# Four graph stages on one core: the walks over 52 batches written out batch by batch in place of hardware loops

### What is the reference?

```python
# x: [3125, 256], src, dst: [50000], D = 256, H = 8, DK = 32
agg = segment_sum(x[src], dst)                    # layer 0 and layer 1
...
def ga_layer(h, src, dst, Wq, Wk, Wv, Wo, g, b):  # twice, in layer 2
    q, k, v = ((h @ w).reshape(n, H, DK) for w in (Wq, Wk, Wv))
    e = sum(q[dst] * k[src], axis=-1) / sqrt(DK)
    a = exp(e - segment_max(e, dst)[dst])
    alpha = a / (segment_sum(a, dst)[dst] + 1e-9)
    agg = segment_sum(v[src] * alpha[:, :, None], dst)
    return layer_norm(agg.reshape(n, H * DV) @ Wo + h, g, b)
...
neighbor_sums = segment_sum(z[src2], dst2)        # layer 3, edges both ways
```

### What was edited?

`each_batch` calls the same `step` for the same batches in the same order, with a Python integer as the batch number every time, and it takes the place of `over_batches` in eight walks: TensorE, ScalarE, VectorE and SyncE of `aggregate` (called twice), and the same four of `attend` (called twice). Addresses and semaphore values that were worked out in registers from the loop variable are constants now. The conditions `in_loop(i) or i >= n` come out the same way. The loads of bins and accumulator places from tables in SBUF (`places`) stay.

```diff
+def each_batch(eng, step, lag=0):
+
+    for i in range(NBATCH + lag):
+        step(i, i % SLOTS)
...
@@ aggregate
-            over_batches(pe, step)
+            each_batch(pe, step)
...
-            over_batches(act, step, last=True)
+            each_batch(act, step)
...
-            over_batches(dve, step, last=True)
+            each_batch(dve, step)
...
-            over_batches(sp, step)
+            each_batch(sp, step)
...
@@ attend
-            over_batches(sp, step, lag=1)
+            each_batch(sp, step, lag=1)
...
-            over_batches(pe, step, lag=3)
+            each_batch(pe, step, lag=3)
...
-            over_batches(act, step, lag=3)
+            each_batch(act, step, lag=3)
...
-            over_batches(dve, step, lag=3)
+            each_batch(dve, step, lag=3)
```

### What did one profiled run look like?

How to read it: one execution, slowest core, us unless ns; L and a number is a source line. 1 busy time by engine, 2 the same in 40 slices (tenths; PEclk the granted TensorE clock), 3 DMA queues, 4 the chain that set the end, 5 groups by cost and what they waited for, 6 DMA issues and landing times. The chain is left out here.

```text
span 3887.8 us, 72004 instructions
## 1 busy us (share of the span) xinstructions
PE 3064.0 (79%) x15504; PEld 2002.7 (52%) x15505; DVE 2879.3 (74%) x7298; ACT 1877.0 (48%) x4622; POOL 1761.1 (45%) x1766
## 2 busy tenths in 40 slices
PE   3788888668888873778788887688888787769797
PEld 2444444334444452655555555465555555459644
DVE  5677777767777737279899888739898898842366
ACT  2577777567777732254444443244444444223201
POOL 3677777477777700165555552025555455100000
PEclk8899999889999996899999999689999999889899
DMA  5576766256666600276666663046666666110272
GB/s 135 166 220 218 220 215 213 85 183 214 216 219 218 220 33 30 94 208 181 176 187 185 180 186 108 19 153 183 181 189 179 177 189 176 55 32 18 97 291 98
DMA packets 295653, 616.74 MB, mean 159 GB/s; under 512 B 122977, under 2 KB 175894, under 8 KB 295446
## 3 DMA queue, kind: packets, MB, share of 16 engines
q0 software_dynamic: 119808, 385.20, 34.5%
q1 hardware_dynamic: 172128, 226.38, 17.0%
q10 hardware_dynamic: 3510, 3.20, 0.2%
HBM read 471.75 MB, written 142.88 MB: 158 GB/s over the span
## 5 line engine op out<-in xcount | busy, mean ns | idle before, releaser
L1518 POOL DMA_INDIRECT rows<-dram_kv,src_idx x832 | 786.4, 945 | 839.9 <-PE bank L1598 459.8
L679 POOL DMA_INDIRECT rows<-dram_x_parts,src_idx x832 | 891.4, 1071 | 301.4 <-issue 252.9
L702 PE MATMUL bank<-src_onehot_a,dst_onehot_a 128*128 128x512 fp8e4 (+1 forms) x3640 | 806.8, 357 | 48.6 <-DVE acc L816 48.5
L1598 PE MATMUL bank<-rows,edge_node 128*128 128x264 f32 x1664 | 583.3, 435 | 87.8 <-DVE acc L1830 83.3
L1555 PE MATMUL bank<-queries,node_edge 128*128 x1664 | 535.8, 406 | 43.7 <-DVE s L1720 33.2
L702 PEld LDWEIGHTS bank<-src_onehot_a,dst_onehot_a 128*128 128x128 bf16 x3640 | 322.6, 98 | 316.6 <-issue 79.8
L816 DVE TENSOR_TENSOR acc<-bank,acc 128x257 f32 (+1 forms) x832 | 350.6, 421 | 172.1 <-PE bank L721 109.6
L1720 DVE TENSOR_TENSOR s<-bank,rows 128x512 f32<-128x512 f32 x416 | 284.7, 684 | 120.1 <-issue 73.5
L1598 PEld LDWEIGHTS bank<-rows,edge_node 128*128 128x128 f32 x1664 | 277.6, 197 | 176.6 <-DVE acc L1830 121.9
L797 DVE TENSOR_SCALAR src_onehot_a<-node_halves,slot_half,slot_one 128x1600 uint16<-128x1600 uint16 x520 | 365.9, 705 | 0.0
L1830 DVE TENSOR_TENSOR acc<-bank,acc 128x264 f32 x832 | 349.8, 420 | 4.9 <-PE bank L1598 4.4
(11 more groups left out here) (292 smaller groups left out, 4876.3 us busy)
## 6 DMA issues: line engine op xcount, KB each, us to landing
dram_edge_counts<-row_counts SPq DMA_DIRECT2D x104, 800.0 KB
rows<-dram_edge_counts SPq DMA_DIRECT2D x25, 800.0 KB
rows<-dram_counts_turned SPq DMA_DIRECT2D x25, 800.0 KB
counts_in<-dram_edge_counts SPq DMA_DIRECT2D x78, 192.0 KB
dram_counts_turned<-counts_out SPq DMA_DIRECT2D x78, 192.0 KB, 2.4
rows<-dram_x_parts,src_idx POOLq DMA_INDIRECT x832
rows<-dram_kv,src_idx POOLq DMA_INDIRECT x832, 4.1
dram_kv<-kv_out SPq DMA_DIRECT2D x50, 260.0 KB, 2.0
```

Source lines behind the costliest of these rows:

```text
L679: pool.indirect_dma_start(t.rows[:, slot, j, 0:3 * width // 2], None, table, bass.IndirectOffsetOnAxis(t.src_i[:, k:k + 1], 0)).then_inc(g ...
L702: mm = pe.matmul(counts(c), dst_onehot[:, ring, n, :], src_onehot[:, ring, n, :].bitcast(F8)[:, edges(c)], start=c in ON_DVE and n == 0, s ...
L1518: pool.indirect_dma_start(t.rows[:, slot, j, :], None, d.kv, bass.IndirectOffsetOnAxis(t.src_i[:, k:k + 1], 0)).then_inc(gathered[slot], 16)
L1598: pe.matmul(t.ps[3 + j % 2][:, 0:W], onehot[:, slot, j, :], t.rows[:, slot, j, 0:W], start=True, stop=True).then_inc(part_done, 1)
```

### How fast was the old version?

| what | value |
|---|---|
| time, median of 3 runs | 3891.01 us (3885.94 to 3891.78) |
| time of the profiled execution | 3889.97 us |
| span of the profiled execution | 3887.8 us |
| TensorE matmul busy | 3064.0 us, 79% |
| VectorE busy | 2879.3 us, 74% |
| ScalarE busy | 1877.0 us, 48% |
| GpSimd busy | 1761.1 us, 45% |
| mean granted TensorE clock | 0.933 of full speed |
| instruction queue (q14) | 175 packets, 1.43 MB |

### What was predicted before the run?

VectorE was taken to bound the attention walks and GpSimd's gathers the aggregations. Savings of 81 us for jumps, 2 for small attention gaps and 2 for aggregation ends make 85 us, 3891 to 3806 us, range 3775 to 3860.

### What happened to the run time?

The edit saved 4.0% of the run time.

The kernel after takes 3735.41 us (median of 4 runs, 3733.26 to 3735.98), the kernel before 3890.09 us. The ratio is 0.9603, with a 95% interval of 0.9586 to 0.962: 155 us less, where 85 were forecast.

The account below looks back on a forecast made before the run.

Parts of the forecast that it names:

- first term: Attention walks, VectorE: removing the jumps to the loop's head saves 22 gaps, 81 us.
- the bound of the attention walks: Attention walks: VectorE bounds them, busy 365.41 of 400 us, against TensorE 325.26 and GpSimd 201.48.
- The jumps: VectorE's gaps before the key product, line 1720: 3.7 us each, at most 24, counted as 22, 81 us saved.
- What lies beside the jumps: Attention walks: nearly all VectorE lacks to full is the gap at line 1720; 2 us for the small gaps elsewhere.
- these small gaps: VectorE at line 1820, 5.9 us in 500, behind a load of places from SBUF that stays; 2 us taken.
- The aggregations: GpSimd's gathers bound them, fixed 0.3 us apart and waiting for nobody; VectorE's issue gaps off the path; 2 us for ends.
- The sum: Whole kernel: 81 + 2 + 2 = 85 us saved, 3891 to 3806 us.
- The way to a slower time: Attention, straight code: VectorE runs dry once in each of 104 batches, 385 us less 85 saved, 4191 us; slower 0.06.

### Why was the prediction right in its first term and wrong in its sum?

**The main cause.** The attention walks are bounded by VectorE, and VectorE's own hardware loop was the cost there. With VectorE's walk of attention alone written out, the kernel took 3753.2 us, 136 less than before; with the walks of the other three engines written out and VectorE's left in its loop, it took 3891.1 us, no change. With the aggregations alone written out it took 3873.2 us, 16 less; 136 and 16 make up 152 of the 155 us. The prediction named VectorE as the bound of the attention walks, and that step held.

**The jumps: right.** The forecast was 22 jumps at 3.7 us, 81 us. The trace before has 22 jumps back in the two walks, with 80.4 us of idle time behind them, and the trace after has none. The price was read from the trace; the count of 22 was luck. The prediction took 24 jumps and left two out because a gap might be hidden beside the first or last round. The reason is another: a loop of 12 rounds jumps back 11 times, and at its last end it goes on without a pause.

**What lies beside the jumps: the step that failed.** The prediction said that nearly all that VectorE lacks to full is the gap at the jump, and gave 2 us to the rest. Its own rows did not say so. VectorE was busy 365.41 of 400 us, so it lacked 34.6, while the gaps at jumps were 26.1 us in 500, or 21 in 400 (24 with an eighth gap, which the list puts down to TensorE). The two walks became 128 us shorter, 80.4 of them at the jumps and 48 beside them. Of these 48, about 20 are other idle time (VectorE idle outside the jumps for 66 us before and 46 after). Most of it stands ahead of the rescale: these small gaps were taken to stay, since a load of table entries stands there, but they fell from 21.5 to 5.7 us over the two walks. The other 28 us are in no idle time at all, as VectorE's busy time itself fell by that much: where an operation's end overlaps the next one's start less, the busy time counts more.

The cause that the timelines show is register work. In its loop VectorE also carries out register operations for addresses and semaphore values (its trace has 6823 of them before and 2465 after over the whole kernel). Where one operation runs for 0.6 us, those of the next are done behind it and cost nothing; behind an operation of 0.15 us, or where a table load comes as well, they delay the next start by 0.06 to 0.10 us. Such delays add up to most of the 0.42 us by which a batch without a jump was longer in the first layer (0.52 in the second), against a forecast of 2 us for everything. A run shows this apart from the jumps, though only in part: with VectorE's walk in 2 rounds of 24 batches, so one jump a layer, the kernel took 3786.2 us, 51 more than with the walk written out. The two batches with jumps are under 9 of these, and about 26 are the 0.27 us by which a batch without waits for TensorE was longer, most of it behind three short operations. The other 16 or so go with waits for TensorE, whose granted clock was 0.94 to 0.95 in these walks against 1.00, and are not explained.

**The aggregations: the second miss.** The prediction said that GpSimd's gathers bound them, since they wait for nobody, and that is so in the traces of both kernels. It took their rate for fixed, and gave 2 us to the ends. It isn't fixed: the least gather takes 0.94 us and the mean 1.071, and the longer ones are those beside VectorE's uint16 comparison. Gathers and comparisons in the trace before:

```profile
1001.74 1.35 POOL L679 DMA_INDIRECT rows<-dram_x_parts,src_idx  x1 [0.30 <-issue]
...
1002.29 0.69 DVE L797 TENSOR_SCALAR src_onehot_a<-node_halves,slot_half,slot_one 128x1600 uint16<-128x1600 uint16 x1
...
1003.40 0.95 POOL L679 DMA_INDIRECT rows<-dram_x_parts,src_idx  x1 [0.30 <-issue]
...
1003.50 0.69 DVE L797 TENSOR_SCALAR src_onehot_a<-node_halves,slot_half,slot_one 128x1600 uint16<-128x1600 uint16 x1
...
1004.65 1.06 POOL L679 DMA_INDIRECT rows<-dram_x_parts,src_idx  x1 [0.30 <-issue]
...
1004.90 0.69 DVE L797 TENSOR_SCALAR src_onehot_a<-node_halves,slot_half,slot_one 128x1600 uint16<-128x1600 uint16 x1
```

These comparisons started within the gather. One that is over by 0.8 us into it (the second) leaves it at 0.95 us; one that still runs then (the first and the third) holds it to 0.12 us behind its own end. A comparison that already runs when the gather starts holds it in another way, to 0.82 us behind its end:

```profile
996.16 0.69 DVE L797 TENSOR_SCALAR src_onehot_a<-node_halves,slot_half,slot_one 128x1600 uint16<-128x1600 uint16 x1
996.36 1.31 POOL L679 DMA_INDIRECT rows<-dram_x_parts,src_idx  x1 [0.30 <-issue]
```

Of the 284 gathers over 1.0 us in the trace before, 176 end 0.12 us behind a comparison and 104 end 0.82 us behind one. With the comparisons replaced by a float32 sum of the same length, the mean gather fell to 0.951 to 0.966 us. In the kernel after, the comparisons fall in other places beside the gathers, the held time over 0.95 us falls from 51.1 and 52.4 us to 38.3 and 42.3 in the two aggregations, and that is the 23 us by which their gathers are shorter. 231 gathers are over 1.0 us there, where 284 were. Part of the exchange can be seen: a comparison that starts 0.4 to 0.5 us into a gather can take about 0.9 us and leave the gather at its 0.95, and there are 91 such comparisons after and 26 before. With the aggregations alone written out the kernel took 3873.2 us, 16 less (10 to 23). Why the places came out better, and whether another edit would turn them for the worse, is not settled: nothing was run that shifts the comparisons alone.

The Trainium skill, page "SBUF — State Buffer", section "SBUF: two separate sides", says in its box on GpSimd's own DMAs that GpSimd can't write its descriptors while VectorE runs an operation in a two-port mode. The held gathers and the two runs with the float32 sum fit this; no run here shows in which mode the comparison runs. The same section says that whichever of the two starts first gets the port for its whole instruction. By the rows above it is otherwise for a gather: it started first, at 1001.74 us, the comparison that started 0.55 us later ran its usual 0.69 us, and the gather was held. The comparisons of 0.9 us show that at other moments it is VectorE that waits.

**The sum.** Forecast were 81 us for the jumps, 2 for the other gaps of the attention walks and 2 for the aggregations, 85 us. Measured are 80 for the jumps, 48 for the rest of the attention walks, 23 for the aggregations and 3.5 between the stages: 155 us.

**The way to a slower time did not come.** The prediction gave 4191 us for the case that VectorE runs dry once a batch on straight code. The trace after shows 2.5 us of waits at all in 400 us of the walk, so straight code comes in ahead of need nearly everywhere. What happens in the pause is shown: in the kernel before, behind each of the 22 jumps, a code packet of 8 KB starts 1.7 to 2.4 us after the jump, and VectorE goes on 1.2 to 1.6 us after the packet's end. Ten rounds of the attention loop brought in 52 such packets, eight rounds of an aggregation's loop 2; with VectorE's walk of attention alone written out, forty batches of attention brought in 24. So the code of VectorE's attention loop was fetched anew in every round, and that of its aggregation loop was not.

Why the one and not the other is argued from the code's size. VectorE's round of four attention batches has 323 records, and the next record stands 3.8 to 4.2 us behind its jump. VectorE's round in an aggregation has 246 records, and the next one stands 0.22 to 0.25 us behind the jump. TensorE's round in attention has 376 records and pauses 0.25 us. The Trainium skill, page "Runtime: NRT & Kernel Launch", section "Instruction fetch mechanics", says that an engine fetches code ahead in blocks of 256 instructions, that most engines hold two blocks and TensorE more, and that a jump to a place outside of them waits for a fetch, while straight code is fetched ahead. The packets behind the jumps agree with it, and so does TensorE's larger round without a pause. By an estimate from the page's figure two blocks hold 512 instructions, though, more than either of VectorE's rounds, so the limit between 246 and 323 does not follow from these figures alone; no run here changed the size of a round under its limit, and where it lies is open.

### What carries over to other kernels?

Where the engine that bounds a stage walks it in a hardware loop, count two costs: the pause behind each jump, which the waits show mostly as "issue" at a steady interval and the instruction queue shows as a packet, and the register operations between short instructions, which the waits show only in part; the second is read from start-to-start times of the same operations. Before a kind of gap is called nearly all of the idle time, set its sum against the idle time of the same stretch. Write out that engine's walk first, since here it gave 136 of 155 us and the other three engines gave nothing in the same stage. An engine that issues gathers back to back is not at a fixed rate: compare its least and its mean duration, and look for what runs beside the long ones.

### What did the runs show of the hardware that was not expected?

- A gather issue of 0.945 us can be held by a uint16 comparison (128x1600, 0.69 us): to 0.12 us behind the end of one that starts in the gather and runs 0.8 us after the gather's start, and to 0.82 us behind the end of one that runs when the gather starts. A float32 sum of the same length holds next to none (0.951 to 0.966 us on average). The comparison suffers as well: one that starts 0.4 to 0.5 us into a gather can take 0.9 us, and the mean went from 705 to 729 ns in the kernel after.
- The time from a jump to the engine's next record differs by more than a factor of ten between loops of one engine: 3.8 to 4.2 us for VectorE's round of 323 records, with 52 code packets in ten rounds, and 0.22 to 0.25 us for its round of 246, with 2 packets in eight.
- With gathers at 0.966 us, loops of the compute engines that cost next to nothing by themselves before cost an aggregation 13.5 us behind its last gather.
